# Banks of a second transformer block shifted by one, a second bank for four heads, four subtractions moved from VectorE to GpSimd

### Which function is being tuned?

```python
# block 0, for each sequence
xn = adaln(x, c, g1, w_ada1, b_ada1)
qkv = bitlinear(xn, w_qkv, b_qkv)
attn = softmax(einsum('bhqd,bhkd->bhqk', q, k) * hd ** -0.5)
o = einsum('bhqk,bhkd->bhqd', attn, v)
x = x + bitlinear(o, w_proj, b_proj)
x = x + bitlinear(gelu(bitlinear(adaln(x, c, g2, ...), w_fc1, b_fc1)), w_fc2, b_fc2)
# block 1, for each sequence
h = film(rmsnorm(x, norm1_w), cond, ...)
attn = softmax((h @ q_w + q_b) @ (h @ k_w + k_b).T * D ** -0.5)
x = x + (attn @ (h @ v_w + v_b)) @ proj_w + proj_b
x = x + gelu(film(rmsnorm(x, norm2_w), cond, ...) @ mlp_w1 + mlp_b1) @ mlp_w2 + mlp_b2
```

### What does the change do?

It has three parts. Block 1's bank jobs are shifted by one from `("fc1", 0, 0)` on: that job shares bank 6 with the one before it, and the last job of a sequence falls on bank 7, so the next sequence's first job finds the other bank. The products of heads 12 and 14 stay in bank 4, and those of heads 13 and 15 go to bank 5, which the late q and k products and the turned maxima used earlier in the pass. Tiles 48, 52, 56 and 60, the first tile of each head of the last group, have their rest subtracted by GpSimd instead of VectorE, in all passes but the first.

```diff
@@ -153,7 +153,8 @@
 EXTRA_DVE = (17, 22, 25, 30, 34, 38)
-LOW_DVE = [e for e in range(KC * HEADS) if e >= FIRST_DVE or e in EXTRA_DVE]
+EXTRA_POOL = (48, 52, 56, 60)
+LOW_DVE = [e for e in range(KC * HEADS) if (e >= FIRST_DVE or e in EXTRA_DVE) and e not in EXTRA_POOL]
 LOW_POOL = [e for e in range(KC * HEADS) if e not in LOW_DVE]
@@ -197,7 +198,7 @@
-    jobs.extend((("o", h), 4) for h in range(H))
+    jobs.extend((("o", h), 4 if h < H - G else 4 + h % 2) for h in range(H))
@@ -223,7 +224,9 @@
-    return [(name, 6 + n % 2) for n, name in enumerate(names)]
+    twice = names.index(("fc1", 0, 0))
+    return [(name, 6 + (n - (n >= twice)) % 2) for n, name in enumerate(names)]
@@ -1260,7 +1263,7 @@
         def head_parts(h):
-            o = banks[:, 4, 0:TT * 2 * LOW].rearrange("p (t s n) -> p t s n", t=TT, s=2)
+            o = banks[:, plan0["o", h][0], 0:TT * 2 * LOW].rearrange("p (t s n) -> p t s n", t=TT, s=2)
```

### What did one profiled run look like?

How to read it: one execution, slowest core, us unless ns; L and a number is a source line. 1 busy time by engine, 2 the same in 40 slices (tenths; PEclk the granted TensorE clock), 3 DMA queues, 4 the chain that set the end, 5 groups by cost and what they waited for, 6 DMA issues and landing times.

```text
span 2249.5 us, 40536 instructions
## 1 busy us (share of the span) xinstructions
PE 1994.8 (89%) x13314; PEld 1008.6 (45%) x13491; DVE 1531.0 (68%) x2693; ACT 1146.7 (51%) x2082; POOL 736.8 (33%) x677
## 2 busy tenths in 40 slices
PE   5778868899988998899989998899988998899889
PEld 3245334544444444544444444444444444544434
DVE  4666667875788757875688767875788757875422
ACT  5376653744456443744456443844456443854230
POOL 2164432631245103631244112631244212631021
PEclk8889989999999999999999999999999999999989
DMA  7533633021321223031421223021321223011212
GB/s 268 177 116 143 215 131 99 26 101 41 129 71 46 78 95 99 26 104 39 131 67 45 79 95 99 26 104 39 130 69 40 85 92 102 26 64 50 94 38 94
DMA packets 85529, 200.87 MB, mean 89 GB/s; under 512 B 7612, under 2 KB 48864, under 8 KB 73144
## 3 DMA queue, kind: packets, MB, share of 16 engines
q1 hardware_dynamic: 80296, 183.27, 24.2%
q10 hardware_dynamic: 5008, 14.71, 1.8%
HBM read 161.97 MB, written 35.72 MB: 88 GB/s over the span
## 4 chain that ended last, share of the span: by engine, by line
PE 40%; issue 30%; POOL 16%; DVE 7%; ACT 5%; DMA 1%; POOLq 0%; ACTq 0%; DVEq 0%; SPq 0%
POOL memory L1239 11%; PE banks L1416 8%; PE banks L1417 8%; PE banks L1418 8%; PE banks L1309 5%; PE banks L1374 5%; DVE memory L994 2%; POOL memory L986 1%; PE banks L1291 1%; PE banks L1360 1%; POOL memory L1162 1%; ACT memory L1027 1%; POOL memory L1456 1%; DVE memory L1001 1%; DVE memory L1009 1%
## 5 line engine op out<-in xcount | busy, mean ns | idle before, releaser
L1417 PE MATMUL banks<-memory 128*128 128x512 bf16 x1512 | 574.8, 380 | 22.2 <-DVE memory L1488 6.6
L1416 PE MATMUL banks<-memory 128*128 128x512 bf16 x1438 | 550.9, 383 | 21.8 <-DVE memory L1664 7.1
L1418 PE MATMUL banks<-memory 128*128 128x512 bf16 x1491 | 566.8, 380 | 1.3
L1239 POOL TENSOR_TENSOR memory<-memory 128x512 bf16<-128x512 f32 x304 | 340.4, 1141 | 313.2 <-ACT memory L1228 311.3
L1228 ACT ACTIVATE memory<-banks 128x512 f32<-128x512 f32 x512 | 290.7, 598 | 136.8 <-PE banks L1221 133.9
L1642 POOL TENSOR_TENSOR memory<-memory 128x512 bf16<-128x512 f32 x128 | 144.6, 1132 | 583.6 <-DVE memory L1637 583.6
L1171 PE MATMUL banks<-memory 96*128 96x512 bf16 x512 | 191.4, 401 | 74.1 <-DVE memory L1183 38.9
L1416 PEld LDWEIGHTS banks<-memory 128*128 128x128 bf16 x1536 | 149.3, 97 | 218.4 <-DVE memory L1664 19.3
L1183 DVE TENSOR_REDUCE memory<-banks 128x1 f32<-128x512 f32 x320 | 207.9, 680 | 43.7 <-PE banks L1171 43.3
L1418 PEld LDWEIGHTS banks<-memory 128*128 128x128 bf16 x1536 | 148.9, 97 | 187.4 <-issue 5.4
L1417 PEld LDWEIGHTS banks<-memory 128*128 128x128 bf16 x1536 | 152.3, 99 | 166.1 <-issue 4.9
(11 more groups left out here) (175 smaller groups left out, 2948.4 us busy)
## 6 DMA issues: line engine op xcount, KB each, us to landing
memory<-weight_parts SPq DMA_DIRECT2D x80, 1024.0 KB, 4.8
memory<-head_parts SPq DMA_DIRECT2D x192, 128.0 KB, 2.8
head_parts<-memory SPq DMA_DIRECT2D x64, 256.0 KB, 2.8
memory<-in_x SPq DMA_DIRECT2D x32, 256.0 KB, 3.5
memory<-ada_rows SPq DMA_DIRECT2D x16, 512.0 KB, 4.5
memory<-in_L_cond_w_fc ACTq DMA_DIRECT2D x2, 4096.0 KB, 14.4
memory<-in_L_cond_mlp_w SPq DMA_DIRECT2D x8, 1024.0 KB, 7.5
weight_parts<-memory SPq DMA_DIRECT2D x8, 1024.0 KB, 4.9
```

What stands on the lines that cost most here:

```text
L1239: eng.tensor_tensor(prob_lo[:, e % RING], expo[:, e % RING], prob_hi[:, e % RING], ALU.subtract).then_inc(ok.sem, 1)
L1416: pe.matmul(bank, lh, rh, start=(k == 0), stop=False)
L1417: pe.matmul(bank, lh, rl, start=False, stop=False)
L1418: mm = pe.matmul(bank, ll, rh, start=False, stop=(k == KC - 1))
```

### How fast was the old version?

| | before |
|---|---|
| median of 3 executions | 2246.85 us (2246.66 to 2249.62) |
| profiled execution, its own time | 2251.33 us |
| its span | 2249.5 us |
| TensorE matmul busy | 1994.8 us (89%) |
| VectorE busy | 1531.0 us (68%) |
| ScalarE busy | 1146.7 us (51%) |
| GpSimd busy | 736.8 us (33%) |
| subtraction of the rest (line 1239) on GpSimd | 304 of 1141 ns |
| subtraction of the rest (line 1239) on VectorE | 208 of 745 ns |
| TensorE idle at line 1256, until VectorE's line 1276 | 13.4 us, 10 times |
| TensorE idle at lines 1416 and 1417, until VectorE's line 1664 | 7.1 us, 8 times, and 6.1 us, 6 times |

### Faster or slower?

Change in run time: -0.14%.

The kernel with the change took 2246.49 us (median of 20 executions, 2241.45 to 2249.13), the kernel before 2248.82 us (20 executions, 2246.33 to 2253.12). The ratio is 0.9986, with a 95% interval of 0.998 to 0.9992: faster by 1.8 to 4.5 us. The medians lie 2.3 us apart, the ratio stands for 3.1 us. The profiled execution took 2242.63 us, with a span of 2240.8 us against 2249.5 us, and so flatters the change.

A forecast was written before the change was run, and what follows sets the result against it. In the last group nearly everything was taken as full, VectorE busy 15.62 of 16.0 us. 6 us there (0.9 in 7 passes) and 0 to 1 us at the borders made 2246.9 - 6.5, about 2240.5 us, range 2231 to 2246.5.

The forecast's parts named there:

- the move to GpSimd: Last group of heads: four tiles subtracted on an idle GpSimd take about 4 x 0.62 = 2.5 us from VectorE.
- the way to a slower kernel: Last group: GpSimd's and VectorE's tiles slow each other, heads wait 0.3 us in four places; near 2252 us, slower chance 0.06.
- The bound by ScalarE: Last head: ScalarE ends tile 63's exponential around 1210.6, so TensorE starts near 1211.2 instead of 1211.91.
- The bank wait: Before the last head TensorE idles 1.53 us until VectorE reads that head's only bank; the second bank removes this.
- TensorE's wait of 1.01 us: Border of two passes: wait for VectorE's last read of a product; the shifted banks remove nearly all of it.
- a wait two products later: After the border TensorE waits 0.86 us for a GpSimd-released VectorE read; the win is lost there, leaving 0 to 1 us.
- The 6 us of the last group: Last group of heads: second bank and four tiles on GpSimd gain 0.9 us a pass, in 7 passes 6 us.

### Why was the prediction right in direction and too large?

**Where the measured gain comes from.** The change made the kernel 3.1 us faster (ratio 0.9986, 1.8 to 4.5 us). Nothing of that is from the last groups of heads, for which two of its three parts were made: in passes in which TensorE's clock stayed at full, the stretch from a pass's first score by key to its last head takes 64.94 us before and 64.96 to 65.00 after. What can be shown to be gained is 1.03 us, once, at the last border of two passes: with the shifted banks alone the stretch there fell from 36.90 to 35.87 us, and with the full change to 35.87 as well. Some 1.2 us more go with the granted clock, whose mean over the runs was 0.9739 of full after and 0.9727 before, at 1.0 us for each 0.001. The rest, about 1 us, is open. The remainder of a pass was some 0.1 us shorter on average, which would make 0.8 us in 7 passes, but it scatters by as much. The first pass was 0.6 us shorter in the profiles (276.84 against 277.47 us), and those of the shifted banks alone and of the second bank alone were shorter by about 1 us (276.42 and 276.51). Each of the three had 3.4 us less at half clock there, so that no part of the change can be named for it.

**The main cause of so little: the second bank and the move to GpSimd cancel.** With the second bank alone that stretch fell by 0.25 us a pass, with the four tiles on GpSimd alone it rose by 0.28, and with both it is the same as before within 0.06. The cause of the rise is contention: in the last four heads VectorE's subtraction of one tile takes 0.68 us alone and 0.76 to 1.26 us when GpSimd works on its own tile, so that three of them took 2.28 to 2.46 us where four had taken 2.49. With the full change but those four tiles subtracted by no engine, no such subtraction took over 0.70 us and the stretch was 0.38 us shorter; with the four tiles done on both engines, the kernel took 2264.03 us. The Trainium skill, page "SBUF — State Buffer", section "SBUF: two separate sides", says of the port pair that the two engines share that it is an exclusive lock and not a bandwidth split, also for a VectorE operation with two SBUF inputs beside a GpSimd operation that reads SBUF. The trace agrees in kind: with the full change VectorE began one of these subtractions 83 times while GpSimd was in one, and in 76 of them it ended 0.54 to 0.60 us behind GpSimd's end, however long it had already run (up to 1.53 us in all). That is 0.08 to 0.14 us less than the 0.68 us of one alone, so a small part of it got done before.

**The step that failed.** The prediction counted the move to GpSimd as pure relief: four tiles on an idle GpSimd were to take 4 x 0.62 = 2.5 us from VectorE, and this and the bank together were to give 0.9 us a pass, 6 us in 7 passes. VectorE got back 0.9 us in the 16 us of the group instead of 2.5, and the stretch got back nothing. GpSimd was idle there, but that isn't the same as free for VectorE's sake. The prediction named this contention only as the way to a slower kernel. With the tiles moved and all heads left in one bank, the kernel was slower, 2251.12 us against 2248.93 (ratio 1.001), but by another path than the one described: the heads waited for VectorE's held-up subtractions, while TensorE's waits for GpSimd's stayed at 2.0 us in all.

The price could have been read before the change. The kernel before ran this subtraction on both engines earlier in each pass, and its trace has, for VectorE (shortest, median, longest of one, in ns):

```profile
L1239 DVE TENSOR_TENSOR memory<-memory x208: 669/684/1522, 181.3 to 1971.6; 128x512 bf16<-128x512 f32 x104
```

The 154 that ran with no subtraction of GpSimd's beside them took 0.67 to 0.70 us. Of the 52 that began while GpSimd was in one, 46 ended 0.55 to 0.60 us behind it, the longest after 1.52 us.

**The bound by ScalarE was too low.** The prediction let the last head start 0.6 us after the last exponential. With the four tiles subtracted by no engine, and so without contention, it was 1.08 us (1205.75 to 1206.83), since VectorE still had two tiles' subtractions to finish when the last exponential ended. So even with the contention gone, the second bank and the relieved VectorE gave 0.34 us a pass, not 0.9.

**What held.** The bank wait did go, and what stood behind it was VectorE's last subtraction: with the second bank alone the last head waited 1.40 us for it. At the border of two passes the prediction said that TensorE's wait of 1.01 us, once removed, comes back as a wait two products later, with 0 to 1 us left in all. At the six borders with block 0's work on VectorE only 0.31 us was won at first, as 0.70 us of idle time without a releaser stood behind the 1.01; the later wait grew from 0.86 to 1.17 us and nothing remained. The seventh, without that work, gave the 1.03 us; the prediction's reason doesn't cover it, so that its 0 to 1 us fits in size is luck.

**The number.** Forecast were 6.5 us, measured 3.1 by the ratio and 2.3 by the medians. The time itself, 2246.49 us, lies 6.0 us above the 2240.5 that were named and 0.01 us inside the upper end of the range, 2246.5. That it lies inside is luck and says nothing for the mechanism. About 2 us of the 6.0 are the starting point, 2246.9 from three executions where twenty gave 2248.82, and 4 us are the gain that was forecast too large. Of the stated chances the larger, 0.62, stood on faster by over 0.2%; what came, 0.14%, falls under the 0.32 for within 0.2%, though its interval reaches to 0.2%. The 6 us of the last group weren't there; the last border and the clock, which the prediction left out, gave some of it back.

### What carries over to other kernels?

An idle engine relieves a full one only if the two don't stand in each other's way. Look in the trace before for the same operation with and without the other engine beside it, here 0.68 and up to 1.52 us, before counting the move as a gain. When a wait is removed, find the event that ended last but one: its distance is the most that can be gained, here 0.25 us of a wait of 1.53. And where the clock moves the total by as much as the change, compare the same stretch in passes at full clock; they repeated to 0.05 us while whole runs of one kernel varied by 7 us and more.

### What did the runs show of the hardware?

- A subtraction that VectorE begins while GpSimd is in one ends 0.54 to 0.60 us behind GpSimd's end (76 of 83 cases with the full change). In the other 7 it took 0.67 us as if alone, and it was GpSimd's that was late, ending 0.90 us behind VectorE's. One that VectorE had begun first wasn't slowed (0.67 to 0.68 us in 21 cases).
- GpSimd isn't favoured in the contention: with the four tiles done on both engines, one of its subtractions ran beside four of VectorE's in close order and took 3.70 us instead of 1.04, while the four took 0.67 to 0.68 us each.
- The mean granted clock of the kernels differed, from 0.9713 with GpSimd's tiles alone to 0.9740 with the second bank alone. In the passes after the first, TensorE was 0.5 to 0.8 busy in the 5 us before the clock fell to half. None of these falls lay in the last four heads, save two in the kernel that does the four tiles on both engines. Why a few tenths of a microsecond in a pass alter how many fall is open; no run tested it.
- At the end of a pass TensorE shows idle time of up to 0.7 us with no releaser once the bank wait is gone (3.6 us in 7 times, 0.7 in 3 before). The wait of 1.01 us there had covered it. What it is, no run tested.
